# Score products for the row maxima on 64 rows of the array, even and odd heads side by side

**Trace summary.** The page is one execution under the profiler, slowest core; times in us unless marked ns, Lnnn a source line. Parts: engine busy times, 40 slices in busy tenths (PEclk is TensorE's granted clock), DMA queues, the critical chain, the costliest instruction groups (busy, mean ns, idle before and its releaser), DMA issues.

```text
span 729.1 us, 13681 instructions
## 1 busy us (share of the span) xinstructions
PE 591.7 (81%) x4818; PEld 514.2 (71%) x4818; DVE 445.2 (61%) x1082; ACT 309.4 (42%) x569; POOL 274.8 (38%) x373
## 2 busy tenths in 40 slices
PE   1889869999625879999899899988688994999940
PEld 0489859999524766787678668756457993999940
DVE  5477645565345778646855884593348772565537
ACT  2643523333212235564466456646565451333310
POOL 0227732444455123333343433222103772344440
PEclk9999989999956568999999999999979997999995
DMA  6764865665161000000000000000011465334229
GB/s 211 203 198 133 236 161 173 205 190 167 66 201 58 2 2 2 3 3 2 2 3 2 2 2 4 3 2 4 15 56 42 151 212 125 102 119 135 80 81 323
DMA packets 55613, 67.05 MB, mean 92 GB/s; under 512 B 14720, under 2 KB 48128, under 8 KB 55552
## 3 DMA queue, kind: packets, MB, share of 16 engines
q1 hardware_dynamic: 48640, 47.26, 22.6%
q0 software_dynamic: 6912, 18.95, 7.1%
HBM read 34.33 MB, written 31.60 MB: 90 GB/s over the span
## 4 chain that ended last, share of the span: by engine, by line
PE 40%; DVE 9%; issue 9%; POOL 7%; ACT 4%; DMA 3%; SPq 1%; POOLq 0%; DVEq 0%; ACTq 0%
PE banks L287 6%; PE banks L288 5%; PE banks L289 5%; PE banks L732 5%; PE banks L748 5%; POOL sorted_x L460 4%; PE banks L672 4%; PE banks L715 4%; DVE masked L1019 2%; PE banks L921 1%; DMA eh<-token_y 1%; ACT prob L521 1%; PE banks L939 1%; DVE qT L987 1%; SPq L349 1%
## 5 line engine op out<-in xcount | busy, mean ns | idle before, releaser
L521 ACT ACTIVATE prob<-banks 128x512 f32<-128x512 f32 x160 | 93.6, 596 | 89.6 <-PE banks L732 89.1
L467 POOL DMA_INDIRECT token_y<-ys,goal x80 | 76.7, 959 | 121.3 <-DVE ys L1310 109.1
L400 POOL TENSOR_SCALAR_AFFINE_SELECT prob<-prob 128x256 f32<-128x256 f32 x128 | 51.3, 406 | 163.9 <-ACT prob L521 163.9
L1019 DVE CUSTOM_DVE_ANT_0 masked<-banks,mask_row 128x384 bf16<-128x384 f32 (+1 forms) x128 | 76.8, 620 | 20.0 <-PE banks L715 19.3
L715 PE MATMUL banks<-kT,qT 128*128 128x128 f32 (+3 forms) x256 | 77.4, 364 | 7.6 <-DVE smax L1019 4.6
L732 PE MATMUL banks<-qT,kT 128*128 128x256 f32 x320 | 73.5, 316 | 4.2 <-ACT prob L521 4.2
L460 POOL DMA_INDIRECT sorted_x<-xn,slot x64 | 65.6, 1026 | 25.5 <-issue 18.9
L732 PEld LDWEIGHTS banks<-qT,kT 128*128 128x128 f32 x320 | 50.1, 192 | 14.7 <-ACT prob L521 7.3
L715 PEld LDWEIGHTS banks<-kT,qT 128*128 128x128 f32 x256 | 45.4, 204 | 20.5 <-DVE smax L1019 13.7
L1023 DVE TENSOR_REDUCE smax<-banks 128x2 f32<-128x512 f32 (+1 forms) x48 | 33.0, 690 | 41.5 <-PE banks L718 41.3
L287 PE MATMUL banks<-eh,exh 128*128 x160 | 56.3, 352 | 0.0
(11 more groups left out here) (181 smaller groups left out, 1565.4 us busy)
## 6 DMA issues: line engine op xcount, KB each, us to landing
stage<-sorted_x SPq DMA_DIRECT2D x40, 256.0 KB, 2.8
stage<-w_exp SPq DMA_DIRECT2D x16, 608.0 KB, 4.5
prob<-token_y SPq DMA_DIRECT2D x12, 512.0 KB, 5.0
sorted_x<-blank SPq DMA_DIRECT2D x1, 5160.0 KB, 20.8
sorted_x<-blank SPq DMA_DIRECT2D x4, 1290.0 KB, 7.3
x<-x_in SPq DMA_DIRECT2D x4, 512.0 KB, 5.4
eh<-token_y SPq DMA_DIRECT2D x4, 512.0 KB, 9.2
out<-x SPq DMA_DIRECT2D x3, 512.0 KB, 6.0
```

What stands on the lines that cost most here:

```text
L400: nc.gpsimd.affine_select(out=w, in_=w, pattern=[[0, 2], [1, P]], compare_op=ALU.is_ge, fill=0.0, base=0, channel_multiplier=-1).then_inc( ...
L467: pool.indirect_dma_start(out=token_y, out_offset=bass.IndirectOffsetOnAxis(ap=goal[:, 2 * p + c:2 * p + c + 1], axis=0), in_=ys[p % 2][:, ...
L521: nc.scalar.activation(prob[u % NPR], banks[:, 5 + u % 2, :], ACT.Exp, scale=HD ** -0.5)\
L1019: nc.vector.tensor_tensor_reduce(masked[u % 2][:, 0:n], banks[:, 3 + u % 2, 0:n], mask_row[:, S - n:S], 1.0, -3e38, ALU.add, ALU.max, smax ...
```

**Timings so far.**

| | before |
|---|---|
| time, median of 3 (us) | 731.66 (727.44 to 733.2) |
| span of the profiled execution (us) | 729.1 |
| TensorE matmul busy (us) | 591.7 (81%) |
| VectorE busy (us) | 445.2 (61%) |
| maxima products, L715 | 256 matmuls, 77.4 us busy, 364 ns mean |
| VectorE maxima, L1019 and L1023 | 76.8 us and 33.0 us busy |
| scores for the exponential, L732 | 320 matmuls, 73.5 us busy |

**Reference program.**

```python
# b = 4, s = 512, NUM_HEADS = 16, HEAD_SIZE = 16
kqv = (_layernorm(x) @ Wqkv + bqkv).reshape(b, s, 3, NUM_HEADS, HEAD_SIZE)
q, k, v = kqv[:, :, 0], kqv[:, :, 1], kqv[:, :, 2]
scores = jnp.einsum('bsnh,btnh->bnst', k, q) / math.sqrt(HEAD_SIZE)
scores = jnp.triu(scores) + -10000.0 * jnp.tril(ones, k=-1)
attn = jax.nn.softmax(scores, axis=2)
out = jnp.einsum('bnkq,bknh->bqnh', attn, v).reshape(b, s, 256)
x = x + out @ Wo + bo
```

**Patch.** Units now hold heads of one kind, even or odd, and two units make a pair. TensorE computes a pair at a time, alternating between an even head on rows 0 to 63 (into one bank) and an odd head on rows 64 to 127 (into the other), each with 64 rows of `qT` and `kT`. A pair is placed at the step that its number gives among 16, so in tiles of 512 and 384 keys TensorE has a pair in every second step; VectorE's `maximum` keeps its steps, and its output takes every second column of `smax`.

```diff
--- before.py
+++ after.py
@@ -73,7 +73,13 @@
 def bound_units(i):
 
     per = TB // (i % TB + 1)
-    return [list(range(h, h + per)) for h in range(0, H, per)]
+    return [list(range(h + odd, h + 2 * per, 2)) for h in range(0, H, 2 * per) for odd in range(2)]
+
+
+def bound_pairs(i):
+
+    units = bound_units(i)
+    return [(n, units[n], units[n + 1]) for n in range(0, len(units), 2)]
 
 
 def score_units(i):
@@ -699,25 +705,31 @@
                 pe.matmul(banks[0:2 * H, 1, 0:P], m_neg[:].rearrange("p a b c -> p (a b c)"), id_r[:],
                           start=True, stop=True).then_inc(s["mt_ps"], 1)
 
-            def bound(i, unit):
+            def bound(i, pair):
 
                 b, j = divmod(i, TB)
                 n = (j + 1) * P
+                unit, even, odd = bound_pairs(i)[pair]
                 u = bound_base[i] + unit
-                heads = bound_units(i)[unit]
                 if unit == 0:
                     pe.wait_ge(s["q_even"], i + 1)
                     pe.wait_ge(s["q_odd"], i + 1)
-                if u >= 2:
-                    pe.wait_ge(s["mx"], u - 1)
-                o = banks[:, 3 + u % 2, 0:len(heads) * n].rearrange("p (h s) -> p h s", s=n)
-                for a, h in enumerate(heads):
-                    mm = pe.matmul(o[:, a, :], qT[i % 4][:, h, :], kT[b % 2][:, h // 2, 0:n], start=True, stop=True)
-                if len(heads) > 1:
-
-                    mm = pe.matmul(o[:, :, n - P:n], id_bf[:], mask_bf[:].unsqueeze(1).to_broadcast([P, len(heads), P]),
-                                   start=False, stop=True, skip_group_check=True)
-                mm.then_inc(s["s1"], 1)
+                o = [banks[:, 3 + (u + d) % 2, 0:len(even) * n].rearrange("p (h s) -> p h s", s=n) for d in range(2)]
+                mm = [None, None]
+                for a in range(len(even)):
+                    for d, h in ((0, even[a]), (1, odd[a])):
+                        if a == 0 and u + d >= 2:
+                            pe.wait_ge(s["mx"], u + d - 1)
+                        rows = slice(64 * d, 64 * d + 64)
+                        mm[d] = pe.matmul(o[d][:, a, :], qT[i % 4][rows, h, :], kT[b % 2][rows, h // 2, 0:n],
+                                          start=True, stop=True)
+                for d in range(2):
+                    if len(even) > 1:
+
+                        mm[d] = pe.matmul(o[d][:, :, n - P:n], id_bf[:],
+                                          mask_bf[:].unsqueeze(1).to_broadcast([P, len(even), P]),
+                                          start=False, stop=True, skip_group_check=True)
+                    mm[d].then_inc(s["s1"], 1)
 
             def scores(i, unit):
 
@@ -789,8 +801,8 @@
                         for unit in units_at(len(score_units(i)), step, 16):
                             scores(i, unit)
                     if 0 <= i + 2 < NT:
-                        for unit in units_at(len(bound_units(i + 2)), step, 16):
-                            bound(i + 2, unit)
+                        for pair in units_at(len(bound_pairs(i + 2)), step, 16):
+                            bound(i + 2, pair)
                     if step == 2 and 0 <= i - 1 < NT:
                         weigh(i - 1, 3)
                     if step in (5, 9, 13) and 0 <= i < NT:
@@ -1020,7 +1032,7 @@
                                                    1.0, -3e38, ALU.add, ALU.max,
                                                    smax[i % 2][:, heads[0]:heads[0] + 1]).then_inc(s["mx"], 1)
                     return
-                nc.vector.tensor_reduce(smax[i % 2][:, heads[0]:heads[-1] + 1],
+                nc.vector.tensor_reduce(smax[i % 2][:, heads[0]:heads[-1] + 1:2],
                                         banks[:, 3 + u % 2, 0:len(heads) * n].rearrange("p (h s) -> p h s", s=n),
                                         X, ALU.max).then_inc(s["mx"], 1)
 
```

**After the run.** The kernel now needs 2.9% more time.

| | before | after |
|---|---|---|
| time, median of 4 (us) | 729.55 (727.16 to 733.2) | 755.62 (746.87 to 759.46) |
| ratio to before, 95% interval | | 1.0286 (1.0225 to 1.0347) |
| span of the profiled execution (us) | 729.1 | 753.3 |
| mean granted clock of TensorE | 0.920 | 0.874 |
| maxima products (us busy, of 256) | 77.4 | 63.1 |

The medians are over all runs and the ratios leave out those more than 1.5% above the fastest of the same kernel, so the 1.0286 here stands beside medians that are 1.036 apart.

The account below looks back on a forecast made before the run. TensorE was taken to bound the short tiles and VectorE the long ones. TensorE came out even (21 us saved, 22 paid); 1.6 us off the 128-key tiles and 1 us off the long ones gave 730 us, between 718 and 744.

Parts of the forecast that it names:

- The sum: TensorE time in the attention stage over four batches: 21 us of streaming saved at best, 22 us of shape changes added; even.
- the streaming saved: Maxima products on both array halves at once: half of 10.4 us per batch, 5.2 at best, 21 over four batches.
- The price of a change of shape: Round trip between 64-row and full products: 0.25 us each, 22 pairs per batch, 5.5 us, 22 over four batches.
- The short tiles: 128-column tiles gain about 0.4 us each (0.44 saved, 0.25 paid), 1.6 in all; 256-column tiles gain nothing.
- The order: Long tiles: odd heads arrive a step earlier, easing VectorE's 2.9 us of waits, but TensorE awaits both banks; 1 us off.
- The named way to a slower end: Round trip costs 0.4 us: 0.15 more on 88 pairs, 13 us of TensorE time, 742 us; slower by over 1% 0.29.

**Why the prediction was wrong.**

The forecast was 730 us, no change, in a range of 718 to 744; the kernel took 755.62 us.

Below, an interval is the time from one tile's projection to the next, named after the maxima that it mostly computes: the tiles of a batch have 128, 256, 384 and 512 keys, and the last two are called long. A pair is an even and an odd head, computed one after the other or, on the two halves of the array, at once. A change of shape is TensorE's step between 64-row and full products.

**The step that failed: TensorE's time was summed at full clock.** The sum set the streaming saved by running two products at once (21 us at best) against the changes of shape (22 us) and called TensorE even, each term at the durations of a trace whose clock was 1.00 there. The change itself moved the clock. In the 512-key intervals the granted clock went from 1.00 to between 0.64 and 0.70, and their length from about 17.2 to about 23 us. That is the main cause of the slowdown: in the other intervals of the second batch, at full clock, the change was worth -0.8, +0.3 and +0.1 us. With one full-row product added to each pair of the long tiles, thus with more work than the changed kernel, two of three 512-key intervals ran at full clock, in 18.4 us instead of about 23.

**What lowers the clock.** In both kernels there is a light stretch in each batch in which VectorE, taking maxima, leaves TensorE busy for only 2.3 to 2.6 of 4 us. Before, TensorE stayed at 2.4 GHz through it; in the second batch after, it fell to 1.2 GHz at about 355.4 us and stayed there until about 369 us. Two things differ in the long tiles: half the rows of the array stand idle in each product, and TensorE changes shape at each pair. With full rows put back there, which takes out these changes of shape too, and the new order kept, the kernel took 731.8 us.

The rows count by themselves. Two kernels with the changed kernel's number of changes of shape in the long tiles tell it. With full rows and a tiny 64-row product per pair the runs had a mean clock of 0.893 to 0.914 and the 512-key intervals 1.00, 1.00 and 0.84; with both products of a pair on the same 64 rows, which stream as long, the runs had 0.855 to 0.870 and those intervals 0.57 to 0.66. The pair of kernels is not quite clean: the heads are paired otherwise, and the tiny products keep TensorE a little busier in the light stretch (2.98 against 2.77 of 4 us). The time that a 512-key interval spent at half clock, 2 x (1 - mean clock) x length, says the same: where the clock fell, it was 6.7 to 10.4 us in the kernels with full rows or with a full-row product added, and 13.7 to 25.8 us in the three whose long tiles had 64-row products alone; in the first batch of two of these the half clock had run on from the tile before.

The changes of shape have a share of the time too, and it is open how much of it comes by the clock. With the tiny products the kernel took 749.8 us, 18 more than without them. Their price at full clock, 0.13 us each in a 384-key interval, makes 8.6 us of that; in the third batch the clock also fell in the 384-key interval, which took 24.62 us instead of 16.08. And the new order alone, with full rows and no change of shape, let the clock fall to 0.83 in two of three 512-key intervals.

The Trainium skill, "TensorE: Matmul & The Clock Gate", Part 1, says that the gate follows how busy TensorE has been and that activity releases the throttle. Busy time alone does not tell these kernels apart: the light stretch of the changed kernel was the busier one (2.63 against 2.34 of 4 us), yet its clock fell, and it stayed down while TensorE was busy for 4.00 of 4 us. The trace agrees with the rule only if the rows at work count as part of the activity, which is inferred from the runs above.

**What it cost.** The 22.79 us interval of the second batch had a mean clock of 0.70, so 2 x 0.30 x 22.79 = 13.7 us at half clock. If TensorE bounds all of that, full clock would take off 6.9 us; the kernel with a full product added per pair, at full clock in 18.4 us, shows about 4.4. Four such batches are an estimated 18 to 28 us, and the profiled executions differ by 24.2 us. The changed kernel's 512-key interval at full clock was never seen, so no closer split is given.

**The price of a change of shape was estimated high.** The sum had 0.25 us for a round trip, taken from TensorE's 32-column pieces. Eight of them, with a tiny product each, added 1.07 us to a 384-key interval, 0.13 us each as it reaches the interval's length, and 1.63 us to the first batch's 512-key interval (16.96 to 18.59, both at 1.00), 0.20 each. A weight load after such a change stood idle for 0.19 to 0.20 us. The Trainium skill, "TensorEngine Tiling (Array Packing)", Key Properties, says that changing the mode drains TensorE; the trace agrees, with these 0.19 us.

**The streaming saved was real but worth little.** The two halves did run at once: two 384-column products took 0.44 us, against 0.61 to 0.62 on the same half. But that took only 0.12 us off a 384-key interval at full clock (16.77 to 16.65), where 8 x 0.18 = 1.4 us of TensorE time had been booked. There VectorE takes the maxima and is the busier of the two where TensorE idles (3.93 of 4 us).

**The short tiles went nearly as said.** In the 128-key ones the halves brought the 0.4 us predicted (15.77 to 15.35 with the order kept), and the order another 0.4 (16.17 to 15.77). The 256-key ones lost 0.3 us where nothing was predicted.

**The order was half right.** The prediction took 1 us off because odd heads arrive a step earlier. That helped: 16.55 to 16.09 us in the 384-key interval with full rows. But the order alone also cost some of the clock, and the kernel with it alone took 1.0048 times as long (1.0011 to 1.0085).

**The named way to a slower end was another one.** It was a round trip of 0.4 us, giving 742 us. The clock was not among the rivals, although the kernel before showed 0.50 to 0.84 in the windows from 250 to 280 us, just ahead of the first 512-key interval.

**Two small slips in the sum.** The start of a 256-column matmul after the last is 0.39 less 0.28, which is 0.11 us and not 0.12. And 731.66 us less the 1.6 us of the short tiles and the 1 us of the long ones is 729 us, from which the 742 is worked out; the 730 is rounded up. Neither changes the outcome.

**What to carry to other kernels.**

Before counting a saving on TensorE, find the stretches in which another engine holds it back: there the saving shortens little, and less of the array at work can cost the granted clock for long after. Packing the array paid where TensorE was the limit and the changes of shape were few (here the 128-key tiles with 2 pairs, 15.77 to 15.35 us), and not in the 256-key tiles with 4. If untouched matmuls last longer in the trace after, read the clock per stretch before looking for waits, and test it by adding work: a stretch that gets shorter with more of it, at a higher granted clock, had been short of clock.

**What the runs showed of the hardware that was not expected.**

- A stretch with work added was shorter: with a full-row matmul of 512 columns more per pair, the second batch's 512-key interval took 18.43 us at clock 1.00 instead of 22.79 at 0.70. The whole kernel's median went from 755.6 to 747.4 us, with overlapping runs.
- Rows that multiply zeros are not idle to the clock: full rows with one half zero gave 0.75 to 1.00 in the 512-key intervals, 64 rows streaming just as long 0.57 to 0.66.
- One light stretch decided over the next 13.6 us: the clock fell at about 355.4 us and was back at about 369 us, though TensorE was busy for 4.00 of 4 us in the windows between.
- Whether the clock falls changes from batch to batch in one execution and from run to run of one kernel: with the order alone the first batch's 512-key interval kept 1.00 and the next two had 0.83, and with halves in the short tiles only four of ten runs had a mean clock of 0.924 (723.8 to 726.1 us) and six 0.900 to 0.911 (731.7 to 737.5 us).
